# A fused image tower layer: the place of one load in the first chunk, and eight chunks written out

### What is the reference?

```python
xq = lsq_quant(x, alpha_a, -128, 127)            # patches, rounded to steps
h = conv(xq, wq, stride=16) + b                  # 64 tokens x 192 per image
# mixer, on layernorm(h):
x_in, z = split(h_n @ in_w.T + in_b)
x_conv = silu(conv3(x_in) + conv_b)
delta = softplus(x_conv @ delta_w.T + delta_b)
B_sel, C_sel = x_conv @ B_proj_w.T, x_conv @ C_proj_w.T   # 16 each
# per token t:
hs = exp(delta_t * A) * hs + delta_t * B_t * x_t
y_t = sum_n(hs * C_t)
h = h + ((y + x_conv * D_param) * silu(z)) @ out_w.T + out_b
# experts, on layernorm(h): 2 of 8 by a grouped gate, and one shared
h = h + sum_e cw_e * (silu(h_n @ w1_e) * (h_n @ w3_e)) @ w2_e + shared(h_n)
```

### Which lines change?

SyncE sends the third chunk's patches (load_x(2)) behind the fifth group of C of the first chunk, and not in front of the third group; the second chunk's small stacking copies (stack_rest(1)) then stand in front of the sixth group and not behind it. The six middle chunks are written out on every engine, with constants in their waits, and the loops are gone. The work on chunk i + 2 is now guarded by `i + 2 < n_chunks`; before, the seventh chunk also quantised, embedded and normalised a ninth chunk, which doesn't exist. Waits that counted on that are dropped or replaced.

```diff
--- before.py
+++ after.py
@@ -402,12 +402,11 @@
                   (tie8, t["tie8"])]
 
 
-        def over_chunks(eng, first, middle, last):
+        def over_chunks(first, middle, last):
 
             first()
-            with eng.Fori(0, (n_chunks - 2) // 2) as k:
-                middle(k * 2 + 1, 1)
-                middle(k * 2 + 2, 0)
+            for i in range(1, n_chunks - 1):
+                middle(i, i % 2)
             last()
 
 
@@ -467,9 +466,11 @@
                         sp.dma_start(xc_rest[part * DR:(part + 1) * DR, toks], src[rows, B]).then_inc(s_xc_rest, 16)
 
             def first_body():
-                for g in range(2, 6):
+                for g in range(2, 5):
                     load_c(0, g)
+                load_x(2)
                 stack_rest(1)
+                load_c(0, 5)
                 load_c(0, 6)
                 store_c(1)
                 load_c(0, 7)
@@ -522,14 +523,11 @@
             store_c(0)
             for g in range(G_RING):
                 load_c(0, g)
-            load_x(2)
             first_body()
-            with sp.Fori(0, n_chunks - 4) as k:
-                body(k + 1)
-
-
-            sp.wait_ge(s_x_in, 16 * n_chunks)
-            sp.sem_inc(s_x_in, 16)
+            for i in range(1, n_chunks - 3):
+                body(i)
+
+
             body(n_chunks - 3, more=False)
             body(n_chunks - 2, more=False)
             body(n_chunks - 1, pre=False, more=False)
@@ -766,7 +764,6 @@
                 elif pre:
                     pe.wait_ge(s_pd_read, c + 3)
                 elif last_body:
-                    pe.wait_ge(s_h0_ready, c + 3)
                     pe.wait_ge(s_ut_ready, c + 2)
                 if k == 0:
                     pe.wait_ge(s_w13_ready, 2)
@@ -826,7 +823,7 @@
                     if post and slot == DOWN[k]:
                         expert_down(i - 1, k, pre)
                 for half in range(2):
-                    if pre and slot == PE_AT["embed"][half]:
+                    if i + 2 < n_chunks and slot == PE_AT["embed"][half]:
                         embed(i + 2, half, post)
 
             def body(i, par, post=True, pre=True):
@@ -868,7 +865,7 @@
                 delta_bc(0, step, False)
             spread_peak()
             spread(0, 0, 0)
-            over_chunks(pe, lambda: body(0, 0, post=False), body, lambda: body(n_chunks - 1, 1, pre=False))
+            over_chunks(lambda: body(0, 0, post=False), body, lambda: body(n_chunks - 1, 1, pre=False))
 
 
             c = n_chunks - 1
@@ -991,8 +988,10 @@
             def xc_copy(c, par, home):
 
                 act.wait_ge(s_xc_ready, c + 1)
-                if home is cv:
+                if home is cv and c + 1 < n_chunks:
                     act.wait_ge(s_h0_ready, c + 2)
+                elif home is cv:
+                    act.wait_ge(s_eg_ready, (c - 1) * EX)
                 else:
                     act.wait_ge(s_zs_ready, c + 1)
                 f(home, xc[par][:], ACT.Copy).then_inc(s_xc_copied, 1)
@@ -1097,16 +1096,16 @@
                     if post and slot == PE_UP[k]:
                         expert_tanh(i - 1, k)
                 for half in range(2):
-                    if pre and slot == ACT_AT["scale_x"][half]:
+                    if i + 2 < n_chunks and slot == ACT_AT["scale_x"][half]:
                         scale_x(i + 2, half)
-                    if pre and slot == ACT_AT["lift_x"][half]:
+                    if i + 2 < n_chunks and slot == ACT_AT["lift_x"][half]:
                         lift_x(i + 2, half)
-                    if pre and slot == ACT_AT["shift_x"][half]:
+                    if i + 2 < n_chunks and slot == ACT_AT["shift_x"][half]:
                         shift_x(i + 2, half)
                 for step in ("relu", "abs", "exp", "ln"):
                     if pre and slot == ACT_AT[step]:
                         softplus(i + 1, step)
-                if pre and slot == ACT_AT["norm_apply1"]:
+                if i + 2 < n_chunks and slot == ACT_AT["norm_apply1"]:
                     norm_apply(i + 2, 0, h0[par])
 
             def body(i, par, post=True, pre=True):
@@ -1164,7 +1163,7 @@
             softplus(0, "ln")
             f(warm[:], neg_half[:, 0:1], ACT.Exp)
             decays(0, 0, 0)
-            over_chunks(act, lambda: body(0, 0, post=False), body, lambda: body(n_chunks - 1, 1, pre=False))
+            over_chunks(lambda: body(0, 0, post=False), body, lambda: body(n_chunks - 1, 1, pre=False))
 
 
             c = n_chunks - 1
@@ -1406,9 +1405,9 @@
                     steps(i + 1, 1 - par)
                 if pre and slot == DVE_AT["step_inputs"]:
                     step_inputs(i + 1, 1 - par, cv)
-                if pre and slot == DVE_AT["embed_out"]:
+                if i + 2 < n_chunks and slot == DVE_AT["embed_out"]:
                     embed_out(i + 2, par)
-                if pre and slot == DVE_AT["stats1"]:
+                if i + 2 < n_chunks and slot == DVE_AT["stats1"]:
                     norm_stats(i + 2, 0, h0[par], s_h0_ready)
 
             def in_peak_local():
@@ -1586,7 +1585,7 @@
             expert_scale()
             steps(0, 0)
             step_inputs(0, 0, zh)
-            over_chunks(dve, lambda: body(0, 0, post=False), body, lambda: body(n_chunks - 1, 1, pre=False))
+            over_chunks(lambda: body(0, 0, post=False), body, lambda: body(n_chunks - 1, 1, pre=False))
 
 
             c = n_chunks - 1
@@ -1668,9 +1667,9 @@
                     inv_std(i - 1, 1)
                 if post and slot == POOL_AT["norm_low2"]:
                     norm_low(i - 1, 1)
-                if pre and slot == POOL_AT["inv_std1"]:
+                if i + 2 < n_chunks and slot == POOL_AT["inv_std1"]:
                     inv_std(i + 2, 0)
-                if pre and slot == POOL_AT["norm_low1"]:
+                if i + 2 < n_chunks and slot == POOL_AT["norm_low1"]:
                     norm_low(i + 2, 0)
                 for k in range(1, EX):
                     if post and slot == UP[k]:
@@ -1698,7 +1697,7 @@
 
             inv_std(0, 0)
             norm_low(0, 0)
-            over_chunks(pool, lambda: body(0, 0, post=False), body, lambda: body(n_chunks - 1, 1, pre=False))
+            over_chunks(lambda: body(0, 0, post=False), body, lambda: body(n_chunks - 1, 1, pre=False))
             inv_std(n_chunks - 1, 1)
             norm_low(n_chunks - 1, 1)
             for k in range(1, EX):
```

### What did one profiled run look like?

The page is one execution under the profiler, slowest core; times in us unless marked ns, Lnnn a source line. Parts: engine busy times, 40 slices in busy tenths (PEclk is TensorE's granted clock), DMA queues, the critical chain, the costliest instruction groups (busy, mean ns, idle before and its releaser), DMA issues.

```text
span 779.8 us, 11209 instructions
## 1 busy us (share of the span) xinstructions
PE 599.2 (77%) x3082; PEld 340.5 (44%) x3082; DVE 614.5 (79%) x986; ACT 485.2 (62%) x736; POOL 584.7 (75%) x499
## 2 busy tenths in 40 slices
PE   2443354878987799679977998689978985998497
PEld 2212112434653366326642564246533653465255
DVE  6878277889888997989898988898988888894142
ACT  3376589677577857777678765875777574341321
POOL 0105698788988899689969897889788988996122
PEclk9655555888999999989997999999987996799699
DMA  8323313324623362336432444234223322430021
GB/s 333 131 79 117 96 49 117 131 85 138 217 66 105 115 219 82 102 91 228 122 102 89 160 155 139 71 123 126 101 88 137 135 83 100 137 130 25 0 83 47
DMA packets 43041, 90.68 MB, mean 116 GB/s; under 512 B 5584, under 2 KB 28496, under 8 KB 41840
## 3 DMA queue, kind: packets, MB, share of 16 engines
q1 hardware_dynamic: 42992, 90.18, 34.4%
HBM read 85.57 MB, written 3.54 MB: 114 GB/s over the span
## 4 chain that ended last, share of the span: by engine, by line
PE 38%; issue 20%; POOL 17%; DVE 13%; ACT 8%; DMA 2%; SPq 1%; POOLq 1%; DVEq 0%; ACTq 0%
PE pf L552 9%; POOL hc L1645 9%; PE pg L552 7%; PE pf L795 6%; POOL work L1664 4%; PE pf L633 3%; PE pf L713 2%; PE pg L681 2%; POOL ya L1653 2%; PE pb L668 2%; PE pf L728 2%; DVE pb L1292 2%; DMA cg<-c_home 1%; ACT xn L918 1%; PE pf L726 1%
## 5 line engine op out<-in xcount | busy, mean ns | idle before, releaser
L1300 DVE TENSOR_TENSOR_SCAN hs<-decay,pb 128x512 f32<-128x512 f32 x192 | 234.4, 1221 | 43.2 <-ACT decay L1024 10.8
L1645 POOL TENSOR_TENSOR hc<-hs,cg 128x512 f32<-128x512 f32 x168 | 219.0, 1304 | 41.9 <-DVE hs L1300 34.5
L1653 POOL TENSOR_TENSOR ya<-ya,hc 128x512 f32<-128x512 f32 x144 | 183.5, 1275 | 11.3
L795 PE MATMUL pf<-w,work 128*128 128x192 f32 x576 | 107.7, 331 | 5.2 <-POOL work L1664 5.1
L1664 POOL TENSOR_TENSOR work<-work,cwg 128x512 f32<-128x512 f32 x64 | 81.4, 1273 | 32.1 <-DMA cwg<-cw_home 18.5
L1292 DVE TENSOR_TENSOR pb<-pb,ut 128x512 f32<-128x512 f32 x128 | 87.8, 686 | 20.1 <-PE pb L668 16.1
L795 PEld LDWEIGHTS pf<-w,work 128*128 128x128 f32 x576 | 96.6, 191 | 15.9 <-POOL work L1664 8.4
L1021 ACT ACTIVATE decay<-dt,a_neg 128x504 f32<-128x504 f32 x128 | 89.9, 705 | 5.0 <-DVE hs L1300 3.3
L552 PE MATMUL pf<-x_parts,w_hi 128*128 128x512 f16 x240 | 75.7, 430 | 8.8 <-DVE work L1377 5.1
L668 PE MATMUL pb<-bc,sel 96*128 96x512 bf16 x128 | 55.3, 433 | 30.3 <-DVE hs L1300 26.9
L1061 ACT ACTIVATE work<-pf,half_unscale 128x512 f32<-128x512 f32 x40 | 27.5, 687 | 69.7 <-PE pf L552 69.4
(11 more groups left out here) (216 smaller groups left out, 1168.3 us busy)
## 6 DMA issues: line engine op xcount, KB each, us to landing
cg<-c_home SPq DMA_DIRECT2D x64, 512.0 KB, 3.6
cg<-c_home SPq DMA_DIRECT2D x128, 128.0 KB, 3.8
cwg<-cw_home SPq DMA_DIRECT2D x32, 512.0 KB, 3.9
xs<-in_x_dram SPq DMA_DIRECT2D x7, 1536.0 KB, 7.4
out_dram<-h SPq DMA_DIRECT2D x8, 384.0 KB, 2.9
work<-in_w_dram SPq DMA_DIRECT2D x2, 1152.0 KB, 11.1
xs<-in_x_dram SPq DMA_DIRECT2D x2, 768.0 KB, 5.8
w<-in_w_dram SPq DMA_DIRECT2D x1, 864.0 KB, 13.9
```

Of the source, the lines that this page charges most:

```text
L795: last = mm(tok_tile(2, tt), eh[k % EH_RING][:, tt * P:(tt + 1) * P], w2[:, e, :], start=False, stop=(k == EX - 1), skip_group_check=True)
L1300: v.tensor_tensor_scan(hs[u % H_RING], decay[u % A_RING], b[:], 0.0, ALU.mult, ALU.add).then_inc(s_h_ready, 1)
L1645: g.tensor_tensor(dst, hs[u % H_RING], cg[slot][:, j, :], ALU.mult).then_inc(s_hc_ready, 1)
L1653: g.tensor_tensor(ya[:, j, :], ya[:, j, :], hc[j], ALU.add).then_inc(s_y_added, 1)
```

### How fast was the old version?

| | before |
|---|---|
| median of 3 runs | 782.21 us (782.04 to 782.67) |
| the profiled execution | 781.55 us |
| its span in the trace | 779.8 us |
| DVE busy | 614.5 us (79%) |
| PE busy | 599.2 us (77%) |
| POOL busy | 584.7 us (75%) |
| ACT busy | 485.2 us (62%) |
| PE granted clock, mean | 0.864 of full speed |

### Did it help?

The edit saved 1.7% of the run time.

The changed kernel takes 769.25 us (median of 4 runs, 767.3 to 770.83) against 782.12 us before: 12.9 us less, a ratio of 0.9833 with a 95% interval of 0.9808 to 0.9859. The profiled execution took 770.14 us and its span is 768.3 us, 11.5 us under the one before; the traced executions differ a little less than the medians.

A forecast was written before the change was run, and what follows sets the result against it. GpSimd was taken to set the pace in the first chunk, and the chain at the seventh chunk's end. Terms of 5.5 + 4.5 + 0.5 = 10.5 us off 782.2 gave 771.7, stated as 772.0 us, between 767.5 and 776.5.

The forecast's parts named there:

- the load: First chunk: with the patches behind the fifth group, GpSimd's subtraction moves from 88.12 to about 82.5 us; 5.5 us won.
- the ninth chunk: End of the seventh chunk: embedding, statistics, evacuation, subtraction and small norm operations for a nonexistent chunk leave the chain; 4.5 us.
- the written-out code: Middle chunks: constants instead of registers save sequencer steps, with sequencers holding only about 1% of the chain; 0.5 us.
- a denser start: First chunk: may lower TensorE's granted clock a little, so 772.0 us was given in place of 771.7.
- The rival: Middle chunks: fetching longer code stalls engines, 2.5 us in each of six chunks, 15 us, giving 787 us; slower: 0.05.

### Why was the prediction right, and where a term of it was not?

The forecast was 772.0 us, a gain of some 10 us out of three terms; 769.25 us was measured, within its range, a gain of 12.9 us. The main cause of the gain was the one named: the third chunk's load had blocked the stream of C in the first chunk, and moving it (with the stacking copies) was worth 5.3 to 6.7 us. Taken one after the other, writing out gave 4.2 us (782.12 to 777.93), the move 5.3 us (to 772.61) and leaving out the ninth chunk 3.4 us (to 769.25). Against these, the forecast's 5.5 us for the load is near, its 4.5 us for the ninth chunk too large, and its 0.5 us for the written-out code far too small; that the one excess covers part of the other shortfall is luck. The terms in turn.

The load, forecast at 5.5 us. The steps were: SyncE's queue blocks group three of C until ScalarE has quantised the second chunk; without that wait GpSimd runs into the second chunk's norm instead, so its subtraction starts at 82.5 us; what is won there reaches the chunk's end. All of them held. The subtraction started at 82.35 us, GpSimd's 7.36 us of idle time became 1.10 us, and with the load put back in front it was idle for 6.79 us again. In three pairs of kernels that differ only in the load's place the first chunk was longer by 6.5 to 7.1 us with it in front (91.9 against 84.8, 91.3 against 84.7, 91.4 against 84.7). That is over the 5.5 us. From the first scan on, the kernel after reached the subtraction 6.2 us sooner than the one before (5.8 us on the trace's clock, and its first scan started 0.5 us later); a further 1.0 us came behind it, where GpSimd's wait for VectorE's scan fell from 2.27 to 1.26 us. The forecast had no term for this. The same edit sends the second chunk's stacking copies in front of the sixth group of C, and TensorE's wait for them fell from 2.55 to 1.48 us. ScalarE's wait for TensorE behind it, 0.90 us, went, and ScalarE's next result is what VectorE waited for ahead of that scan. That the copies give this 1.0 us is read from the traces, as no run moved them alone. In the time of the whole kernel the load's place was worth 5.3 and 5.7 us with the middle written out, and 6.7 us as the only change to the kernel before (8.2 us by the ratio of its runs, with an interval of 6.2 to 10.2 us). It is the largest part of the 12.9 us. The forecast also took 0.3 us off its sum because a denser start might lower TensorE's granted clock; it rose in the first chunk, from 0.58 to 0.65.

The ninth chunk, forecast at 4.5 us. Its work was indeed on the path at the end of the seventh chunk, and it measured 3.0 us with the load in front and 3.4 us with it moved. The seventh chunk became 79.2 us in place of 82.3. The term was too large because it took the whole row of steps away and nothing in its place. The chain of waits of the changed kernel, in that stretch, shows what came up:

```profile
619.33 1.25 issue
620.59 0.84 ACT cvt L986
621.45 1.28 ACT L1020
...
624.63 1.16 DVE dt L1275
625.81 0.95 DVE ut L1281
```

ScalarE's logarithm of the eighth chunk's step sizes, with a table load of 1.28 us on either side of it (the first shows as issue), and VectorE's two products from it now stand where the ninth chunk's tokens stood. They were there before, just behind. With the ninth chunk's work put back and nothing else, ScalarE's logarithm ended at 621.23 us, much as here (621.43 us), but VectorE began the first product 2.6 us later:

```profile
627.21 0.93 DVE L1276 TENSOR_TENSOR dt<-zt,cvt 128x768 f32<-128x768 f32 x1
```

The work that stood between is the ninth chunk's evacuation and statistics, 1.14 us each, on VectorE.

The written-out code, forecast at 0.5 us. This is the step that was wrong in size. It came out at 4.2 us by the medians when nothing else was changed. The argument was that the sequencers hold about 1% of the chain. Their register steps are small, but the jump itself was not counted: in the trace of the kernel before VectorE stands idle for 2.00 us and ScalarE for 1.67 us at a jump back, at 312 us, and VectorE again for 1.95 us at 475 us; after, no such idle time is left.

```profile
312.24 0.70 DVE L1292 TENSOR_TENSOR pb<-pb,ut 128x512 f32<-128x512 f32 x1 [2.00 <-issue]
...
474.83 0.70 DVE L1292 TENSOR_TENSOR pb<-pb,ut 128x512 f32<-128x512 f32 x1 [1.95 <-issue]
```

The Trainium skill, page "Runtime: NRT & Kernel Launch", section "Instruction fetch mechanics", says that a taken branch whose target is outside the instructions at hand has to fetch them before it goes on. The traces agree in part: VectorE's stops come once for each jump and nowhere else, but ScalarE stopped at four of the six traced jumps only, and GpSimd at none. That the stop is the fetch is not shown by a run.

Yet the jumps are not simply worth their idle time. Writing out was worth 4.2 us by the medians and 3.2 us by the ratio (0.22% to 0.61%, or 1.7 to 4.8 us) with the load in front and the ninth chunk kept, 1.9 us by the medians and 0.2 us by the ratios with the load moved and the ninth chunk kept, and with loops put back over the second to fifth chunk the changed kernel took 768.6 us, no more than without them. In the traces the middle chunks are no shorter without loops (the third and fourth together take 162.8 to 164.4 us in the four kernels with a jump there, 163.5 to 164.0 us in the four without). The granted clock of these two chunks bears on it: 0.96 before, 0.94 after. TensorE's clock falls to its lower level behind its idle time of 4.6 to 4.9 us in each, and in the fourth chunk again behind one of 2.6 to 2.8 us. The view of busy times in stretches (of TensorE alone: busy, instructions, clock) shows it. The fourth chunk before:

```profile
317.00:329.00 12.00, 8.56 (x52) 1.00 0.23 72
329.00:335.00 6.00, 4.45 (x19) 0.72 0.22 53
335.00:346.00 11.00, 7.35 (x51) 1.00 0.40 130
346.00:353.00 7.00, 5.61 (x21) 0.76 0.15 51
```

and after:

```profile
308.00:319.00 11.00, 10.00 (x61) 1.00 0.42 136
319.00:329.00 10.00, 6.39 (x33) 0.66 0.29 86
329.00:340.00 11.00, 6.53 (x36) 1.00 0.25 79
340.00:346.00 6.00, 5.15 (x18) 0.72 0.36 99
```

Before, full speed is missed by 0.28 of 6 us and 0.24 of 7 us, 3.4 us in all; after by 0.34 of 10 us and 0.28 of 6 us, 5.1 us. The chunk before takes 80.3 us and the one after 82.0 us, so the clock may take what the chunk behind a jump otherwise makes up. But part of the low clock falls in TensorE's idle time (after, the clock is at 0.50 from 321 us on, and TensorE works again only from 322.61 us), where it costs nothing, and no run isolated the clock: that it is the cause is not shown. In the last chunk the traces before and with nothing but the writing out differ by 1.7 us the other way: there TensorE had been idle for 2.01 us before two groups of matmuls, its clock fell, and they took 4.29 us; with 1.58 us of idle time they took 2.59 us at the full clock. Those two profiled executions differ by only 1.9 us in all. So what writing out gained in them hangs for a good part on where TensorE's idle times fall. How much of the 4.2 us is that, over all executions, stays open: executions of one kernel differ by up to 6.6 us (777.75 to 784.33 us for the kernel before), and the runs don't tell the parts of this term apart below about 2 us.

The rival, that a longer program would be slower to fetch and cost 15 us, did not show, and its price of 2.5 us in each chunk had no run or row behind it: with all middle chunks written out, VectorE, ScalarE and GpSimd have no idle time of over 0.5 us put down to issue in them.

### What carries over to other kernels?

A queue that sends transfers in program order passes on every wait in it: a large load that waits for a buffer holds back the small ones behind it, which could go at once. Look for the engine that is idle just behind such a wait, and price the move by what the engine would meet next, not by the idle time alone. Where a pipeline works some items ahead, look at its last rounds for work on items that don't exist; and take a gain of one or two microseconds from rearranged code in such a kernel for real only after several executions.

### What was not expected of the hardware?

A jump back in a hardware loop stopped VectorE for 1.94 to 2.19 us in every traced kernel that had one, and at four of these six jumps ScalarE for 1.64 to 1.73 us, but not GpSimd. In the changed kernel the third to sixth chunk repeated to 0.1 us (81.9 to 82.0 us), with a clock of 0.94 in each, while before they alternated between 82.7 and 80.3 to 81.0 us: removing a stop of 2 us from every second chunk made the rhythm regular, and no faster. And one half-speed stretch of TensorE, after 2.0 us of idle time in place of 1.6, cost the last chunk 1.7 us.
